# A graph layer and a product-key layer in one kernel: 73 runs of edges in place of 74, a fused step in the chain of maxima, and work moved between engines and along their queues

## The diff under test

`MOST` = `WN` - 1 = 73 runs are gathered, folded and paired; the buffers and the spread keep 74, and the last column of `logit` is set to 0. `ACT_WINDOWS` falls from 64 to 48. The two steps at lines 1178 and 1179 become one instruction with the sign turned, and the exponential takes a scale of -1. GpSimd's part of unit 14 waits for `segrows_ready` and stands between the third and the fourth of its head one-hots. On TensorE the own products are moved by quarters of a unit; in the z products one order changes; the turn of group 0 moves from before the seventh to before the fifth eighth of `down(1)`. On VectorE the routing weights are built in two steps, columns 0 to 15 first, and group 1's pass is taken out of the loop. The core of the diff:

```diff
+MOST = WN - 1
-ACT_WINDOWS = 64
+ACT_WINDOWS = 48
@@ gpsimd
-            pool.wait_ge(seg_done, COLS)
+            pool.wait_ge(seg_done, HEAD + MOST)
...
-            for i in range(HEAD):
+            def head_source(i):
...
+            for i in range(3):
+                head_source(i)
             pool.wait_ge(hi_ready[0], 15)
+            pool.wait_ge(segrows_ready, 1)
             nc.gpsimd.tensor_tensor(half(wlo, 0, 0), half(raw, 0, 0), half(whi, 0, 0).bitcast(F32), ALU.subtract)\
                 .then_inc(lo_ready[0], 1)
+            for i in range(3, HEAD):
+                head_source(i)
@@ scalar
-            nc.scalar.activation(ex[:], peak[:], ACT.Exp).then_inc(ex_ready, 1)
+            nc.scalar.activation(ex[:], peak[:], ACT.Exp, scale=-1.0).then_inc(ex_ready, 1)
...
-            window_destinations(0, 24)
+            window_destinations(0, 32)
             hi(1, 7, parts=(0,))
-            window_destinations(24, 44)
+            window_destinations(32, ACT_WINDOWS)
             hi(1, 7, parts=(1,))
-            window_destinations(44, ACT_WINDOWS)
@@ vector
+            link(nc.vector.memset(logit[:, COLS - 1:COLS], 0.0))
...
-            for w in range(WN):
+            for w in range(MOST):
...
-            link(nc.vector.tensor_scalar(peak[:], peak[:], ba_b[:, 0:1], None, ALU.add))
-            nc.vector.tensor_tensor(peak[:], logit[:], peak[:], ALU.subtract).then_inc(diff_ready, 1)
+            nc.vector.scalar_tensor_tensor(out=peak[:], in0=peak[:], scalar=ba_b[:, 0:1], in1=logit[:],
+                                           op0=ALU.add, op1=ALU.subtract).then_inc(diff_ready, 1)
...
             head_destination(1)
+            window_destinations(1)
+            head_destination(2)
             dve.wait_ge(lo_ready[0], 15)
             lo(0, 7, parts=(1,))
-            window_destinations(1)
-            head_destination(2)
             head_destination(3)
             window_destinations(2)
             head_destination(4)
+            window_destinations(3)
             lo(1, 7, parts=(0,))
-            window_destinations(3)
...
             nc.vector.tensor_copy(hT_sb[:], bank(1)[0:2 * PD, 0:N]).then_inc(hT_copied, 1)
+            lo(1, SLOT_W, down=True, parts=(1,))
             dve.wait_ge(sim_done, 1)
...
-            lo(1, SLOT_W, down=True, parts=(1,))
...
+            def routes(cols):
...
+            routes(slice(0, GX))
             weigh(0)
-            lo(0, SLOT_W + 1)
-            with dve.Fori(1, NG - 1) as g:
+            lo(0, SLOT_W + 1, parts=(0,))
+            gT_lo_part(0)
+            lo(0, SLOT_W + 1, parts=(1,))
+            routes(slice(GX, XP))
+            weigh(1)
+            lo(1, SLOT_W + 1, down=True)
+            lo(0, SLOT_W + 2)
+            with dve.Fori(2, NG - 1) as g:
@@ tensor
             both_parts(0, nT, 0, 12, start=True, parts=(0,))
             node_bias(0, 3, NH, start=False)
-            pe.wait_ge(seg_done, COLS)
+            both_slice(0, nT, 0, 12, 2)
+            pe.wait_ge(seg_done, HEAD + MOST)
...
-            both_parts(0, nT, 0, 12, parts=(1,))
+            both_slice(0, nT, 0, 12, 3).then_inc(used[0], 1)
+            both_slice(0, nT, 0, 13, 0)
...
+            both_slice(0, nT, 0, 13, 1).then_inc(used[1], 1)
             pe.wait_ge(segrows_ready, 1)
...
-            both_parts(0, nT, 0, 13)
+            both_parts(0, nT, 0, 13, parts=(1,))
...
-            both_parts(4, zT, P, 18, consume=False)
+            both_parts(4, zT, P, 18, parts=(0,), consume=False)
             last_tile(zT, 18, parts=(0,), consume=True)
+            both_parts(4, zT, P, 18, parts=(1,), consume=False)
...
-                    if within and c == C - 2:
+                    if within and c == C // 2:
```

40 lines of the change are left out of this document (23 added, 17 removed).

## The program it belongs to

```python
n_f = layernorm(x)
feat = concat([n_f[src], n_f[dst]])              # 8192 x 2048
e = relu(feat @ W + b)                           # W, b: hh for edges 0..127, oo for 128..767, ho for the rest
logit = e @ W_a + b_a                            # one number for each edge
m = segment_max(logit, dst)                      # one maximum for each node
ex = exp(logit - m[dst])
alpha = ex / segment_sum(ex, dst)[dst]
z = segment_sum(alpha * n_f[src], dst)           # 256 x 1024
x = x + relu(concat([n_f, z]) @ W_new + b_new)   # hn for nodes 0..63, on for 64..255
y = layernorm(x)
sim = (y @ hasher_w.T) @ keys.T                  # 256 x 256
vals, idx = top_4(sim); w = softmax(vals)
x = x + scale * sum_k w_k * silu(y @ values_down[idx_k]) @ values_up[idx_k]
```

## Baseline

| | |
|---|---|
| median of 3 runs | 738.42 us (738.08 to 739.32) |
| profiled execution, its own time | 737.6 us |
| its span, first to last instruction | 735.9 us |
| TensorE busy | 699.2 us (95% of the span) |
| VectorE busy | 502.1 us (68%) |
| ScalarE busy | 384.2 us (52%) |
| GpSimd busy | 217.0 us (29%) |
| granted TensorE clock, mean | 0.993 of full speed |

### Profiler output for the unedited kernel

How to read it: one execution, slowest core, us unless ns; L and a number is a source line. 1 busy time by engine, 2 the same in 40 slices (tenths; PEclk the granted TensorE clock), 3 DMA queues, 4 the chain that set the end, 5 groups by cost and what they waited for, 6 DMA issues and landing times.

```text
span 735.9 us, 9609 instructions
## 1 busy us (share of the span) xinstructions
PE 699.2 (95%) x3313; PEld 547.5 (74%) x3313; DVE 502.1 (68%) x693; ACT 384.2 (52%) x502; POOL 217.0 (29%) x338
## 2 busy tenths in 40 slices
PE   3999999899989899999998999999999999999998
PEld 3877877686555556577877888888888888888886
DVE  5998697598999999658887535645346554456453
ACT  4855789767756545747554433543424534345440
POOL 4073268798886885600500000000000000000000
PEclk9999999999999999999999999999999999999999
DMA  8975332432000005508556366444664545654411
GB/s 293 383 273 213 115 114 75 156 123 106 1 1 1 0 2 194 218 1 326 174 186 216 127 228 227 131 182 151 221 228 158 180 149 197 228 188 154 176 52 58
DMA packets 55179, 114.22 MB, mean 155 GB/s; under 512 B 2245, under 2 KB 35397, under 8 KB 55146
## 3 DMA queue, kind: packets, MB, share of 16 engines
q1 hardware_dynamic: 54538, 112.95, 43.1%
q0 software_dynamic: 160, 0.66, 0.3%
q10 hardware_dynamic: 448, 0.20, 0.1%
HBM read 112.74 MB, written 1.05 MB: 155 GB/s over the span
## 4 chain that ended last, share of the span: by engine, by line
PE 59%; POOL 14%; DVE 11%; ACT 8%; issue 6%; DMA 2%; DVEq 0%; SPq 0%; ACTq 0%; POOLq 0%
PE ps L1368 17%; PE ps L1370 17%; PE ps L1369 17%; POOL peak L556 5%; POOL pen L561 4%; POOL oh_src L558 4%; DVE wlo L858 3%; PE ps L1337 2%; ACT chunk_col L677 2%; ACT oh_dst L771 2%; PE ps L1602 2%; ACT chunk_gap L672 1%; ACT whi L614 1%; POOL wlo L567 1%; DVE ps L1046 1%
## 5 line engine op out<-in xcount | busy, mean ns | idle before, releaser
L858 DVE TENSOR_TENSOR wlo<-raw,whi 128x2048 fp32r<-128x2048 f32 x99 | 224.7, 2292 | 64.0 <-ACT whi L614 63.2
L614 ACT ACTIVATE whi<-raw 128x2048 fp32r<-128x2048 f32 x104 | 196.3, 1911 | 87.6 <-PE ps L1370 66.4
L1368 PE MATMUL ps<-whi,nT 128*128 128x512 f32 x392 | 158.3, 404 | 0.2 <-ACT act_g L814 0.2
L1370 PE MATMUL ps<-wlo,nT 128*128 128x512 f32 x392 | 154.4, 394 | 0.0
L1369 PE MATMUL ps<-whi,nT 128*128 128x512 f32 x392 | 154.0, 393 | 0.0
L1046 DVE SCALAR_TENSOR_TENSOR ps<-ps,xt 128x1024 f32<-128x1024 f32 x80 | 97.2, 1227 | 1.9 <-PE ps L1394 1.0
L1368 PE MATMUL ps<-whi,gT_hi 128*128 128x512 f32 x240 | 93.5, 390 | 1.7 <-issue 1.7
L1370 PE MATMUL ps<-wlo,gT_hi 128*128 128x512 f32 x240 | 93.5, 389 | 0.0
L1369 PE MATMUL ps<-whi,gT_lo 128*128 128x512 f32 x240 | 93.4, 389 | 0.0
L1301 DVE TENSOR_TENSOR gw<-act_g,route 128x512 f32<-128x512 f32 x32 | 20.7, 689 | 105.2 <-ACT act_g L822 105.1
L1368 PEld LDWEIGHTS ps<-whi,nT 128*128 128x128 f32 x392 | 74.5, 190 | 18.8 <-issue 3.6
(11 more groups left out here) (270 smaller groups left out, 922.8 us busy)
## 6 DMA issues: line engine op xcount, KB each, us to landing
raw<-n_L_ffn_values_down_dram SPq DMA_DIRECT2D x16, 2048.0 KB, 8.3
raw<-in_L_ffn_values_up_dram SPq DMA_DIRECT2D x16, 2048.0 KB, 7.4
raw<-in_L_gnn_W_hh_dram SPq DMA_DIRECT2D x8, 1024.0 KB, 6.8
raw<-in_L_gnn_W_oo_dram SPq DMA_DIRECT2D x8, 1024.0 KB, 6.4
raw<-in_L_gnn_W_ho_dram SPq DMA_DIRECT2D x8, 1024.0 KB, 4.8
raw<-in_L_gnn_W_hn_dram SPq DMA_DIRECT2D x8, 1024.0 KB, 4.9
raw<-in_L_gnn_W_on_dram SPq DMA_DIRECT2D x8, 1024.0 KB, 5.2
xt<-in_x_dram SPq DMA_DIRECT2D x4, 512.0 KB, 7.0
```

The costliest lines, as they stand in the source:

```text
L614: nc.scalar.activation(half(whi, s, j, down), half(raw, s, j, down), ACT.Copy)\
L858: nc.vector.tensor_tensor(half(wlo, s, j, down), half(raw, s, j, down), half(whi, s, j, down).bitcast(F32), ALU.subtract)\
L1368: nc.tensor.matmul(o, a_hi, b_hi, start=start, stop=False)
L1370: return nc.tensor.matmul(o, a_hi, b_lo, start=False, stop=stop)
```

## Forecast, written ahead of the run

TensorE, busy for 95% of the span, was taken to bound the kernel. Gains of 5.0 (to the end of the pairs), 0.1 (z products) and 2.0 us (routing) made 7.1 off the 738.4 median: 731.3 us, range 729.3 to 735.0.

## On the chip

Faster: a run takes 0.95% less time than it did.

The changed kernel takes 731.0 us (median of 4 runs, 730.3 to 732.84) against 738.87 us for the kernel before on the same chip: a ratio of 0.9905, 95% interval 0.9888 to 0.9922. The profiled execution took 730.32 us, its span is 728.0 us, the mean granted clock 0.997.

What follows compares the result with a forecast made beforehand.

Steps and rivals of the forecast that it cites:

- One run fewer: Window runs: TensorE leaves out four gathering products, 0.98 us; VectorE's last maximum ends about 1.3 us earlier.
- Own products ahead of the transposes: At the maxima: TensorE's wait goes, the transposes come 0.5 us earlier and VectorE's reduction 1.1 us earlier.
- The fused step: VectorE's maxima chain: the step waits for GpSimd's end and finishes 3.1 us earlier (bounds 2.3 and 3.7).
- 48 on ScalarE: TensorE's sixth eight: one rounding fewer ahead, 1.8 us on top of 3.1; pairs end 5.0 us earlier, ScalarE last by 0.4.
- The z products: Unit 18's wait of 0.18 us goes but mostly returns at unit 19: 0.1 us gained (0 to 0.3).
- Routing: Second layer's group 0: TensorE's idle 0.47 and 1.72 us go, less 0.2 lateness: 2.0 us gained (0.9 to 2.2).
- 1: Rival: the clock falls again after the small products of 8 columns, 1.5 us less 0.4: 732.4 us; chance 0.14.
- 2: Rival: TensorE's gap at 392.24 is its own queue, code and not data; 1.7 us come back: 733.0; chance 0.08.
- 3: Rival: narrow routing steps are not cheaper, 0.45 us each, so group 0's turn waits 1.1 us: 732.4; chance 0.07.
- 4: Rival: VectorE stands behind GpSimd's normalisation, TensorE gets unit 15's rests 3.7 us late: 740.0, slower by 1.6; chance 0.04.

Runs made afterwards that it cites:

- 74-run kernel: Changed kernel with the 74th run gathered, folded and paired again instead of filled in: ratio 0.9919 to the kernel before.
- before-fused: Kernel before with only the two steps of the maxima fused into one, GpSimd's order left old: ratio 0.9997 to the kernel before.
- one bias product: Changed kernel with units 12 and 13's own products in old order and one 128-row bias product a bank, not two of 5 rows: ratio 0.9865, median 728.42 us.
- two old orders of GpSimd: Changed kernel with all six head one-hots ahead of GpSimd's product, ratio 0.9913; kernel before with only the fused step, ratio 0.9997.
- old routing: Changed kernel with the old order of the routing alone, routes over all 256 columns at once: ratio 0.9919 to the kernel before.

## Review

### Why the prediction was right, step by step

- **One run fewer:** last maximum 1.74 us earlier (275.66 against 277.40), of which 0.41 lies ahead of the runs: 1.3 as said. By the 74-run kernel the run is worth 1.05 us at the end of the pairs.
- **Own products ahead of the transposes:** the wait went, the transposes came 0.94 and the reduction 1.38 earlier (0.53 and 0.97 without the 0.41; 0.5 and 1.1 foretold). But the cause was read wrongly: the missing run alone does this, and the products put ahead cost 0.39 us. What is left for the new order is the clock: it fell behind the small products in the three profiles in which TensorE waited half a microsecond or more at both places (before, before-fused, one bias product), and in none of the eleven others, two of them with the old order too but with only 0.13 and 0.15 us of wait at the first place. But that gain is not shown: in one bias product the pairs ended no later for the fall.
- **The fused step:** `diff_ready` 3.48 earlier (3.07 without the 0.41; 3.1 foretold), at 284.62, 0.24 after GpSimd's end. VectorE reached it only 0.10 before that end, so it was hardly held; the prediction had it wait 0.6 there. It came later because its way from the reduction took 7.1 us and not 6.6: it waited 0.47 for the small products (282.60), where the prediction had the own products ahead of them hold the chain up little. The later arrival just used up that wait, so the size came out although the way there was read wrongly. The Trainium skill, "SBUF — State Buffer", section "Who interferes with whom", says that a VectorE instruction with two SBUF inputs contends with one of GpSimd that reads SBUF, and that whichever issues second waits for the whole of the other. The trace agrees in the two old orders of GpSimd (2.72 and 1.61 us). But line 1178 before, held as long (2.65), reads one tensor, `peak`, so the two inputs of the fused step are not what made it wait.
- **48 on ScalarE:** the wait at the sixth eight went; 2.27 us come back without it, fall of the clock included. The end of the pairs is 5.52 earlier, 5.1 without the 0.41, against 5.0. Which engine ends last there was wrong: ScalarE, forecast to be last by 0.4, has its 48th one-hot at 298.86 (294.95 and 3.91), a microsecond ahead of the sixth eight, and TensorE needs 11.33 us from the pairs to it (288.51 to 299.84), not 10.8.
- **The z products:** 0.1 gained foretold, 0.32 lost; within what this stretch varies by itself (38.88 to 40.11).
- **Routing:** the mis-sized term, 2.0 foretold and 2.55 measured. The mechanism was right: fourteen narrow steps took 3.9 us (372.10 to 376.00; 3.8 foretold), no wait is left at 378.13 or 384.49. The two waits were taken from the idle column, 0.47 and 1.72. That counts from the modelled end of a product, 0.39 us after its start, while the next could start 0.23 after it: each gap is 0.16 us more. From start to start:

```profile
385.80 0.39 PE L1370 MATMUL ps<-wlo,nT 128*128 128x512 f32 x1
390.13 0.39 PE L1370 MATMUL ps<-wlo,nT 128*128 128x512 f32 x1
```

are the last products ahead of 386.65 and 392.24 in the trace before: 0.85 and 2.11 us, less 0.23 each, make 2.50. And the lateness that was set against them at 0.2 came to 0.08: TensorE waits 0.29 us for the second silu (373.23), against 0.21 before (378.39).
- **Rivals.** 1: no fall here; where it came back with both waits, in one bias product, it did not move the end of the pairs, so the 1.5 us set for it is not seen. 2: data, not code, by the 0.10 us in the old routing and the gap that is gone in the new. 3: a narrow step takes 0.29 or 0.18, not 0.41. 4: the high one-hot beside GpSimd's normalisation took 1.21 us, the lower price of the forecast, and unit 15's rests 2.28. VectorE was held only at two head one-hots there, 1.05 us (293.94 and 300.86) where the others take 0.33 to 0.53: 1.4 us in all, where more than 5 were needed.

The time, 731.0 against 731.3, is nearer than the terms, and that is in part luck. By the spans 7.9 us went and not 7.1: 0.55 more in the routing, 0.4 ahead of the runs, where the clock fell once and not twice, 0.1 in the pairs and 0.15 behind them, less 0.4 among the z products. But around the span lies 0.6 us more after (730.32 less 728.0) than before (737.6 less 735.9).

### What to carry to other kernels

Cut every profile at the same events and compare the distances: a change of 0.3 us showed there, while single runs of one kernel spread over 2 to 6 us, in part for reasons far upstream. Size a wait of TensorE from start to start, not by its idle time. A wait can also have a price behind it, the clock: in two edits after which TensorE had to wait for one-hots the granted clock fell behind the wait. In one that added 0.58 us to 1.69; in the other 6 us at half clock, 3 us by estimate, outweigh the waits of 1.03 and 0.80.

### What the runs showed of the hardware

- Behind the eight 5-row products in a row, with TensorE never idle, the granted clock fell to 0.5 for some 3 us in part of the executions: near 72 us in 4 of 11 profiles with that row of products, near 147 us in 5 of 11. From the first dot of all to the first of a run it is 125.30 to 125.50 us in the five of them without a fall, 126.79 to 127.55 in the three with one and 128.28 to 128.33 in the three with two: some 1.5 us a fall. The clock did not fall there in the three profiles without that row. That the row is the cause is not proven by that, as five of the eleven with it had no fall either.
- Not every fall costs time. Among the runs, which VectorE takes at 1.34 us each, near 217 to 221 or 241 to 244 us, the clock fell in five of the ten profiles with 73 runs and two bias products a bank. From the first dot of a run to the last it is 100.26 to 100.49 us in these and 100.24 to 100.48 in the others. Nor did the fall behind the small products move the end of the pairs in one bias product (33.12 us behind the dot with it, 33.12 and 33.09 without).
- A change between products of 5 and of 128 rows costs 0.2 us of TensorE; a product filled up with zeros to 128 rows takes no longer (0.23 us from start to start either way).
- GpSimd's product of two tensors held VectorE's step to its end, whether that read two tensors in SBUF (2.72 and 1.61 us) or one (2.65, line 1178 before). Beside its normalisation, which reads one tensor, VectorE's rests (2.28 us) and one-hots of sixteen runs (1.21), which read two, took what they take elsewhere, while two head one-hots, which read one, took 1.05 in place of 0.33 to 0.53. In the trace before one of the two-input ones was held there too, 1.65 at 302.00.
